# Reordering a two-image pipeline: corrections behind scans, edge halves a round later, adding stores behind edge copies, wide logs for two more chunks

**Profiler page.** The page is one execution under the profiler, slowest core; times in us unless marked ns, Lnnn a source line. Parts: engine busy times, 40 slices in busy tenths (PEclk is TensorE's granted clock), DMA queues, the critical chain, the costliest instruction groups (busy, mean ns, idle before and its releaser), DMA issues.

```text
span 305.6 us, 4051 instructions; the slowest of 8 cores (301.0 to 305.6 us)
## 1 busy us (share of the span) xinstructions
PE 257.7 (84%) x1260; PEld 135.3 (44%) x1260; DVE 226.2 (74%) x445; ACT 198.5 (65%) x386; POOL 78.2 (26%) x133
## 2 busy tenths in 40 slices
PE   0087999899999999999999997987958678899960
PEld 0065566455555556645545443543523323444420
DVE  2668459558755836567989798989978869999760
ACT  3534243575656667559887768686677978999540
POOL 5934700033120316301232210411020214232210
PEclk9999559999999997999999999999997999999995
DMA  7999920557988163491347567266700639778793
GB/s 220 279 314 279 179 74 6 180 133 189 230 240 254 53 212 95 167 290 46 97 138 155 131 128 196 17 141 136 195 9 11 79 59 174 131 123 125 123 149 114
DMA packets 25138, 44.85 MB, mean 147 GB/s; under 512 B 5850, under 2 KB 19640, under 8 KB 25117
## 3 DMA queue, kind: packets, MB, share of 16 engines
q1 hardware_dynamic: 20109, 33.53, 37.8%
q0 software_dynamic: 5008, 11.07, 23.8%
HBM read 13.46 MB, written 19.45 MB: 108 GB/s over the span
## 4 chain that ended last, share of the span: by engine, by line
PE 29%; DVE 27%; issue 16%; DMA 11%; SPq 9%; ACT 5%; POOL 1%; DVEq 0%; ACTq 0%; POOLq 0%
PE ps_md L1434 21%; DVE sums L1230 7%; DMA stg<-in_xP 5%; SPq L643 4%; DMA edge<-sums 4%; DVE sums L1207 3%; DMA sh<-hl 2%; DVE hl L1230 2%; SPq L591 2%; PE ps_p L1377 2%; SPq L649 2%; DVE w L1266 1%; PE ps_md L1338 1%; DVE xin L1278 1%; DVE edge L1259 1%
## 5 line engine op out<-in xcount | busy, mean ns | idle before, releaser
L1434 PE MATMUL ps_md<-hl,w 128*128 128x448 f16 (+1 forms) x378 | 80.0, 356 | 1.4 <-DVE w L1165 1.4
L1434 PE MATMUL ps_md<-sh,w 128*128 128x448 f16 (+3 forms) x294 | 63.5, 355 | 2.0 <-ACT x L887 2.0
L591 POOL DMA_DIRECT2D sh<-hl x84 | 40.4, 492 | 90.3 <-PE ps_md L1434 74.9
L1434 PEld LDWEIGHTS ps_md<-hl,w 128*128 128x128 f16 x378 | 37.0, 99 | 38.0 <-DVE w L1165 2.7
L1434 PEld LDWEIGHTS ps_md<-sh,w 128*128 128x128 f16 (+1 forms) x294 | 28.5, 98 | 28.9 <-ACT x L887 2.6
L887 ACT ACTIVATE x<-ps_md,yb 128x448 f32<-128x448 f32 x42 | 26.4, 628 | 21.8 <-PE ps_md L1434 16.1
L1327 PE MATMUL ps_md<-sums,cst 128*128 128x448 f32 x60 | 27.6, 564 | 5.1 <-ACT stg L928 3.1
L1010 DVE BATCH_NORM_STATS2 st<-xin 128x6 f32<-128x448 f32 x27 | 15.1, 614 | 15.3 <-DMA xin<-in_xP 15.3
L1230 DVE TENSOR_TENSOR_SCAN sums<-xq 128x464 f32<-128x464 f32 x24 | 25.2, 1105 | 0.4 <-ACT xq L902 0.4
L892 ACT ACTIVATE squared<-x 128x448 bf16<-128x448 f32 x42 | 24.2, 577 | 1.3
L902 ACT ACTIVATE xq<-x,nb,rs 128x448 f32<-128x448 f32 x30 | 20.5, 747 | 0.0
(11 more groups left out here) (203 smaller groups left out, 448.6 us busy)
## 6 DMA issues: line engine op xcount, KB each, us to landing
out_xP<-x SPq DMA_DIRECT2D x13, 703.5 KB, 5.1
xin<-in_xP SPq DMA_DIRECT2D x9, 672.0 KB, 6.6
sh<-hl SPq DMA_DIRECT2D x84, 56.0 KB, 2.5
out_xP<-w POOLq DMA_DIRECT2D x5, 703.5 KB, 7.4
out_xP<-xin POOLq DMA_DIRECT2D x4, 703.5 KB, 7.3
out_xP<-stg POOLq DMA_DIRECT2D x4, 703.5 KB, 7.1
sums<-in_xP SPq DMA_DIRECT2D x4, 672.0 KB, 12.9
hl<-stg SPq DMA_DIRECT2D x3, 672.0 KB, 7.4
```

The lines of the kernel that those rows point to most:

```text
L591: eng.dma_start(sh[row:row + EACH, SLOT[c], parts, 2:2 + CPX], hl[place:P:SHIFT_PERIOD, tiles, src_parts, a:a + CPX]).then_inc(ready[SLOT[ ...
L1434: last = nc.tensor.matmul(ps_m[m % 2][:, 0:CPX + e], w16[0:k_rows, i, f, wpart, n * P:(n + 1) * P], rhs, start=(t == 0), stop=(t == len(te ...
```

**Timings so far.**

| what | value |
|---|---|
| time, median of 3 runs | 324.6 us (323.76 to 325.21) |
| time of the profiled execution | 307.44 us |
| its span, slowest of 8 cores | 305.6 us |
| TensorE busy | 257.7 us (84%) |
| VectorE busy | 226.2 us (74%) |
| ScalarE busy | 198.5 us (65%) |
| GpSimd busy | 78.2 us (26%) |
| granted TensorE clock, cores | 0.954 to 0.975 |

**Reference program.**

```python
def _L1_conv_ref(x):                       # WINDOW = (1, 5, 20)
    s = box_sum(box_sum(x, 1, w0), 2, w1)  # 5 wide along the image row
    num = box_sum(s * s, 3, w2)            # 20 wide over the channels
    d = box_sum(box_sum(box_sum(x * x, 1, w0), 2, w1), 3, w2)
...
    denum = d * norm[None, :, :, None]
    return jnp.nan_to_num(num / denum, nan=FILL)

# x is (16, 56, 56, 384) f32; _gn is a group norm over 32 groups
x = x + _L0_conv_ref(_gn(x), ...)   # shifted x @ w_h, x @ w_c, gates from their mean, then @ w_p
x = x + _L1_conv_ref(_gn(x))
```

**Patch.** In the overlapped rounds "fix" moves directly behind "window", "edge" of a chunk moves from the end of its own round into the next one, ScalarE's "ssq" moves behind the second projection, and the adding store becomes a word of its own ("add") behind the "edges" copies. In the last round the chunks END-1 and END of image 0 go through the wide form (dens, nums, logs, ratio), which before only image 1's chunks did. The very last chunk's den goes into the banks ps_m[0], ps_p and ps_m[1], and the own-channel products of its first two tiles are issued as "ahead", before the numerators of the chunk before it.

```diff
--- before.py
+++ after.py
@@ -181,6 +181,8 @@
     READS = ((0, 1, 2, 3, 4, 5, 6), (6, 5, 4, 0, 1, 2, 3))
     STAGED = (4, 5, 6)
     END = CHUNKS - 1
+    LAST = CHUNKS * B - 1
+    WIDE = END - 1
     EDGES, EDGE_N = edge_rows(C)
     LOWROW = P // 2
     EDGE_K = LOWROW + EDGE_N
@@ -515,6 +517,18 @@
         s_out = sem("last_out_written")
         s_last = sem("last_out_stored")
 
+        def den_bank(done, n):
+
+            if done == LAST:
+                return (ps_m[0], ps_p, ps_m[1])[n][:, 0:CPX]
+            return (ps_dens[:, n, :] if done >= WIDE else ps_den[(KT * done + n) % 2])[:, 0:CPX]
+
+        def logged(done, n):
+
+            if done < WIDE:
+                return KT * done + n
+            return KT * WIDE + done - WIDE + (n if done == LAST else min(n, 1))
+
         def wait(eng, s, value):
 
             if value > 0:
@@ -536,26 +550,26 @@
         ROUND_BOTH = (
             "staged moments1 fold:0 fold:1 gather norm1 fold:2 fold:3 fold:4 fold:5 clear square:0 fix:0 project:0.0 keep:0.0 "
             "ssq:0 energy:0 project:0.1 keep:0.1 edges:0 low:0 square:1 fix:1 project:0.2 keep:0.2 ssq:1 energy:1 edge:0 "
-            "edges:1 low:1 window:0@2 project:1.0 keep:1.0 project:1.1 keep:1.1 project:1.2 keep:1.2 window:1@2 edge:1",
+            "edges:1 low:1 window:0@2 project:1.0 keep:1.0 project:1.1 keep:1.1 project:1.2 keep:1.2 window:1@2",
         ) + tuple(
-            f"tile:{c}.0 tile:{c}.1 tile:{c}.2 window:{c + 2} square:{c + 2} quotient:{c}.0 quotient:{c}.1 quotient:{c}.2 "
-            f"project:{c + 2}.0 keep:{c + 2}.0 fix:{c + 2} ssq:{c + 2} project:{c + 2}.1 energy:{c + 2} keep:{c + 2}.1 "
-            f"edges:{c + 2} project:{c + 2}.2 keep:{c + 2}.2 "
-            + f"low:{c + 2} " + (f"window:{END} square:{END} " if c == END - 3 else "")
-            + f"window:{c + 2}@2 edge:{c + 2}" for c in range(END - 2)) + (
-            f"project:{END}.0 keep:{END}.0 fix:{END} ssq:{END} project:{END}.1 energy:{END} keep:{END}.1 edges:{END} "
-            f"project:{END}.2 keep:{END}.2",)
+            f"tile:{c}.0 tile:{c}.1 tile:{c}.2 window:{c + 2} fix:{c + 2} square:{c + 2} quotient:{c}.0 quotient:{c}.1 "
+            f"quotient:{c}.2 edge:{c + 1} project:{c + 2}.0 keep:{c + 2}.0 project:{c + 2}.1 keep:{c + 2}.1 ssq:{c + 2} energy:{c + 2} "
+            f"edges:{c + 2} project:{c + 2}.2 keep:{c + 2}.2 add:{c} low:{c + 2} "
+            + (f"window:{c + 2}@2" if c < END - 3 else f"window:{END} fix:{END} square:{END}")
+            for c in range(END - 2)) + (
+            f"project:{END}.0 keep:{END}.0 energy:{END} project:{END}.1 keep:{END}.1 ssq:{END} window:{END - 1}@2 "
+            f"project:{END}.2 keep:{END}.2 edge:{END - 1} edges:{END}",)
 
         A, Z = END - 2, END - 1
         ROUND_LAST = (
             f"moments1 tile:{A}.0@1 quotient:{A}.0@1 tile:{A}.1@1 gather norm1 fix:0 square:0 quotient:{A}.1@1 "
-            f"tile:{A}.2@1 ssq:0 energy:0 edge:{END}@1 quotient:{A}.2@1 edges:0 tile:{Z}.0@1 square:1 fix:1 "
-            f"tile:{Z}.1@1 quotient:{Z}.0@1 window:{END} quotient:{Z}.1@1 tile:{Z}.2@1 edge:0 quotient:{Z}.2@1 ssq:1 "
-            f"energy:1 edges:1 tile:{END}.0@1 quotient:{END}.0@1 tile:{END}.1@1 quotient:{END}.1@1 tile:{END}.2@1 "
-            f"quotient:{END}.2@1 fix:2 square:2",
-        ) + tuple(f"dens:{c} nums:{c} logs:{c} energy:{c + 2} edge:{c + 1} ssq:{c + 2} edges:{c + 2} ratio:{c} "
+            f"tile:{A}.2@1 ssq:0 energy:0 edges:0 quotient:{A}.2@1 edge:{END}@1 add:{A}@1 dens:{Z}@1 nums:{Z}@1 square:1 "
+            f"logs:{Z}@1 fix:1 window:{END} ratio:{Z}@1 edge:0 ssq:1 energy:1 edges:1 add:{Z}@1 dens:{END}@1 nums:{END}@1 "
+            f"logs:{END}@1 ratio:{END}@1 add:{END}@1 fix:2 square:2",
+        ) + tuple(f"dens:{c} " + (f"ahead:{END} " if c == END - 1 else "")
+                  + f"nums:{c} logs:{c} energy:{c + 2} edge:{c + 1} ssq:{c + 2} edges:{c + 2} ratio:{c} add:{c} "
                   f"fix:{c + 3} square:{c + 3}" for c in range(CHUNKS))
-        BY_CHUNK = ("low", "square", "window", "fix", "ssq", "energy", "edges", "edge", "tile", "quotient", "dens", "nums", "logs", "ratio")
+        BY_CHUNK = ("add", "ahead", "low", "square", "window", "fix", "ssq", "energy", "edges", "edge", "tile", "quotient", "dens", "nums", "logs", "ratio")
 
         def items(words, i):
             for word in " ".join(words).split():
@@ -694,7 +708,7 @@
                 elif what == "edges":
 
                     copy_edges(sp, i, c, EDGES if i < B else EDGES[0::2], s_e)
-                elif what == "ratio" and c == CHUNKS - 1:
+                elif what == "ratio" and CHUNKS * (i - 1) + c == LAST:
 
                     for kt in range(KT):
                         sp.wait_ge(s_out, kt + 1)
@@ -745,20 +759,14 @@
                     pool.wait_ge(s_stc, 16 * len(STAGED))
                     for r in ratios:
                         clear_pads(r, s_rz)
-                elif what == "quotient" and n == KT - 1:
+                elif what == "edges" and i == B:
+
+                    copy_edges(pool, i, c, EDGES[1::2], s_ep)
+                elif what == "add" and CHUNKS * (i - 1) + c < LAST:
 
                     done = CHUNKS * (i - 1) + c
                     pool.wait_ge(s_rat, KT * (done + 1))
                     pool.wait_ge(s_st[c], 16 * i)
-                    pool.dma_start(out_v[i - 1, c], ratio(done), accum_op=ALU.add).then_inc(s_acc[done % len(ratios)], 16)
-                elif what == "edges" and i == B:
-
-                    copy_edges(pool, i, c, EDGES[1::2], s_ep)
-                elif what == "ratio" and c < CHUNKS - 1:
-
-                    done = CHUNKS * (i - 1) + c
-                    pool.wait_ge(s_st[c], 16 * i)
-                    pool.wait_ge(s_rat, GM + KT * (c + 1))
                     pool.dma_start(out_v[i - 1, c], ratio(done), accum_op=ALU.add).then_inc(s_acc[done % len(ratios)], 16)
                 elif what == "read" and i < 0:
 
@@ -925,7 +933,7 @@
                             act.wait_ge(s_rz, len(ratios) * 2)
                         wait(act, s_acc[done % len(ratios)], 16 * (done // len(ratios)))
                     r = ratio_tile(done, n)
-                    nc.scalar.activation(r, pixels(ps_den[m % 2][:, 0:CPX]), ACT.Ln, bias=tinyc[:, :],
+                    nc.scalar.activation(r, pixels(den_bank(done, n)), ACT.Ln, bias=tinyc[:, :],
                                          scale=float(WINDOW_W)).then_inc(s_ln, 1)
                     act.wait_ge(s_ln, m + 1)
                     nc.scalar.activation(r, r, ACT.Exp, scale=-1.0).then_inc(s_rec, 1)
@@ -934,20 +942,20 @@
 
                     done = CHUNKS * (i - 1) + c
                     act.wait_ge(s_acc[done % len(ratios)], 16 * (done // len(ratios)))
-                    if c == CHUNKS - 1:
+                    if done == LAST:
                         for n in range(KT):
                             r = ratio_tile(done, n)
                             act.wait_ge(s_den, KT * done + n + 1)
-                            nc.scalar.activation(r, pixels(ps_dens[:, n, 0:CPX]), ACT.Ln, bias=tinyc[:, :],
+                            nc.scalar.activation(r, pixels(den_bank(done, n)), ACT.Ln, bias=tinyc[:, :],
                                                  scale=float(WINDOW_W)).then_inc(s_ln, 1)
-                            act.wait_ge(s_ln, GM + c + n + 1)
+                            act.wait_ge(s_ln, logged(done, n + 1))
                             nc.scalar.activation(r, r, ACT.Exp, scale=-1.0).then_inc(s_rec, 1)
                         return
                     act.wait_ge(s_den, KT * (done + 1))
                     r = ratio_all(done)
                     nc.scalar.activation(r, all_pixels(ps_dens), ACT.Ln, bias=tinyc[:, :],
                                          scale=float(WINDOW_W)).then_inc(s_ln, 1)
-                    act.wait_ge(s_ln, GM + c + 1)
+                    act.wait_ge(s_ln, logged(done, KT))
                     nc.scalar.activation(r, r, ACT.Exp, scale=-1.0).then_inc(s_rec, 1)
 
             act.wait_ge(s_zero, 3)
@@ -1268,17 +1276,18 @@
                 elif what == "ratio":
 
                     done = CHUNKS * (i - 1) + c
-                    dve.wait_ge(s_num, KT * (done + 1 if c < CHUNKS - 1 else done))
-                    dve.wait_ge(s_rec, GM + c + (1 if c < CHUNKS - 1 else 0))
+                    if done < LAST:
+                        dve.wait_ge(s_num, KT * (done + 1))
+                        dve.wait_ge(s_rec, logged(done, KT))
                     for n in range(KT):
-                        if c == CHUNKS - 1:
+                        if done == LAST:
                             dve.wait_ge(s_num, KT * done + n + 1)
-                            dve.wait_ge(s_rec, GM + c + n + 1)
+                            dve.wait_ge(s_rec, logged(done, n + 1))
                         r = ratio_tile(done, n)
                         nc.vector.scalar_tensor_tensor(r, pixels(ps_num[n][:, 0:CPX]), TINY, r, ALU.add,
```

(47 more changed lines are left out.)

**After the run.** New time over old: 1.0088, so slower.

| | kernel before | changed kernel |
|---|---|---|
| executions compared | 306.84 to 308.98 us | 309.04 to 311.58 us |
| ratio to before, 95% interval | | 1.0088 (1.0049 to 1.0128) |
| profiled execution: time, span of slowest core | 307.44, 305.6 us | 310.07, 308.2 us |
| granted TensorE clock, cores | 0.954 to 0.975 | 0.937 to 0.956 |

The change makes the kernel 0.9% slower.

A forecast was written before the change was run, and what follows sets the result against it. In the overlapped rounds VectorE (36.69 of 40 us) and TensorE (37.55) were taken as nearly full, TensorE capping the gain. Terms 3.5 + 2 + 0.5 + 0.5 = 6.5 us took 324.6 to about 318 us, range 313.5 to 323.

The forecast's parts named there:

- The edge copy has a whole round to land: Overlapped rounds: VectorE's 5.2 us edge-copy wait goes, 3.5 us booked; 2 us more before the second image's statistics.
- Wide logs leave only 0.5 us of the 3.74 us wait: Last round: wide logs use all three den banks with little overlap, so only 0.5 us gain is booked.
- The adding store no longer sits ahead of the edge copies in GpSimd's queue: Last round, GpSimd's queue: the 3.74 us wait for edge copies should go; 0.5 us of it booked.
- The steady chunks of image 1 stay as they are: Image 1's steady chunks: no change claimed, with VectorE full.
- 0.5 us at the end: Last den, 3.46 us ScalarE wait: products ahead save 1.6 us matmul, delay numerators 0.8 us; 0.5 us booked.
- The rival way to a slower kernel: TensorE already fills the rounds, wide logs add about 2 us for each of two chunks: about 327.5 us; slower 0.07.

**Why the prediction was wrong.**

**The main cause.** The prediction was 318 us against 324.6, 2% faster, and the kernel became 0.9% slower. The change moves adding stores of 703 KB each onto copies that an engine waits for, at two places. With only these two stores moved in the changed kernel, the time from image 0's statistics to VectorE's end fell from 168.9 to 159.5 us, where the kernel before needs 167.4; two executions of that kernel took 299.93 and 301.54 us beside 307.5 to 309.94 for the kernel before. So the change carries a gain of about 8 us (167.4 - 159.5 = 7.9) and a loss of 9.4 (168.9 - 159.5).

**Place one, the last chunk's projection.** SyncE copies shifted rows for image 1's last projection while GpSimd's store of image 0's chunk 3 goes out. In the slowest core of either kernel this store moved from 3.0 us behind the last of these copies to 0.4 us ahead of it. On the seven cores with the loss the last copy, which landed in 2.3 to 2.5 us before, now takes 5.4 to 7.4 us. TensorE stops for 5.0 to 6.0 us on seven of eight cores where it had stopped for up to 2.3, and it restarts at the 1.2 GHz level, seven matmuls in 2.77 us where they took 1.50. With that store alone held back the last copies landed in 2.3 to 2.8 us, the stop fell to at most 1.95 us, and the kernel took 0.9963 of the time before (0.9934 to 0.9992).

**Place two, image 1's third chunk.** The new place of the store of image 0's last chunk but one, behind the edge copies of image 1's second chunk in GpSimd's queue, made it wait for sums that it does not need, so that two stores left 0.6 us apart and a third soon after. Edge copies landed in 9.1 us, not in about 3, VectorE waited for them up to 5.2 us, and the time from image 1's first quotient to VectorE's end rose from 39.2 to 43.6 us. With that store alone put directly behind its quotient the stretch took 38.8 us, and the kernel 0.9919 of the time before (0.9894 to 0.9944). The Trainium skill, "DMA: Bandwidth & Descriptors", section "Issuing engines are not separate DMA queues", says that DMAs started by the sync and the gpsimd engine run on the same 16 DMA engines and interleave; the trace agrees, as GpSimd's stores changed the landing of SyncE's copies from 2.5 to 9.1 us.

**Step by step.**
- The edge copy has a whole round to land, 3.5 us gained in the rounds and 2 us before image 1's statistics: right, where the stop is absent. From image 0's statistics to image 1's it took 101.0 us before and 95.7 with the two stores moved, 5.3 us against 5.5 booked. VectorE's wait for the edge copies fell from 5.2 to 0.1 us, and ScalarE's two waits for the corrections (8.5 and 4.64 us) and TensorE's for the logs (2.9 us) to 0.0.
- Wide logs leave only 0.5 us of the 3.74 us wait: too low. From image 1's statistics to its first quotient it was 27.3 us before and 25.8 after the change, 1.5 us, and 2.3 with both stores moved. VectorE does wait for the wide exponential, 1.69 us once, but that is less than the wait it replaces.
- The adding store no longer sits ahead of the edge copies in GpSimd's queue: this is the step that failed. It was priced as a benefit in the order of issue, and the 3.74 us wait that it was to remove did go. That the same store then waits behind these copies for sums it has no use for, and then shares the DMA engines with the next store and the next copies, was not priced at all. The same blind spot is in the step that moves the edge subtraction a round later: it was priced by VectorE's wait alone, and not that with the subtraction (1.20 us and a wait of 1.25) out from ahead of the quotient, the store behind the quotient leaves 6.4 and not 8.6 us behind the first of SyncE's shifted copies, and meets the last of them.
- The steady chunks of image 1 stay as they are: wrong as the change stands, with 43.6 us from image 1's first quotient to the end of VectorE's work and not 39.2, and right once the store stands elsewhere (38.8).
- 0.5 us at the end: the size fits, as with the stores apart that stretch is 38.8 us against 39.2, but no run shows that it comes from the products done ahead. ScalarE's wait for the last den, from which it was worked out, is as long as before (3.40 and 3.46 us).
- The rival way to a slower kernel was a TensorE that already fills the rounds, and wide logs that cost 2 us a chunk. The kernel did become slower, but neither took part: the rounds were shorter, and the wide logs gained.

The 324.6 us that the sum started from was itself 17 us above the profiled execution's 307.44. The forecast noted the gap and still argued from the larger number, so its range of 313.5 to 323 us lay above the times that are compared here, 306.84 to 308.98 us before and 309.04 to 311.58 us after. The 6.5 us of the forecast, taken off 307.44 us, are about 301 us, close to what the kernel with the two stores moved took.

**What stays open.** Why SyncE issues its ten shifted copies in 7.1 us on one core and in up to 8.9 us on others, which decides how far the last one falls behind the store; the store of chunk 2, which the change also delays, by about 6 us, is a candidate that no run moved. With the first loss removed alone, the second grew by 1.9 to 2.2 us, also for an unknown reason. Which DMA engines hold which part of the copies was not looked into.

**What to carry to other kernels.**

A large store is not free because nothing waits for it: list what else is on the DMA engines until it lands (7 to 8 us for a store here, up to 13.7 where they met), and ask of each such copy who waits for it. When words are reordered, look at what each one newly waits behind in its own queue, since a store held up for a reason that is not its own leaves together with the next one. When work moves across the instruction that releases a store, check again its distance to the copies of the other queues: here 3.0 us behind the last copy became 0.4 us ahead of it.

**What the runs showed of the hardware.**

- The place of a copy against one store decided its time: a shifted copy (28 or 56 KB) issued between 0.5 us ahead of a 703 KB adding store and 0.1 us behind it landed in 2.3 to 2.6 us (cores 0 and 6 of the changed kernel), and the last copy, where it was issued 0.4 to 1.6 us behind the store, in 5.4 to 7.4 us (seven cores).
- Edge copies of 33 to 36 KB, issued by SyncE and GpSimd behind two 703 KB adding stores 0.6 us apart, took 9.1 us to land; with the stores 6.4 us apart they took 2.5 us. The stores themselves took 9.7, 9.8 and 13.7 us against some 7.3.
- A stop of TensorE of 5.98 us was followed by matmuls at nearly twice their time (2.77 against 1.50 us for seven), a stop of 1.89 us by none (1.49 us). The length of the stop is not all of it: with the shifted copies issued first and the second store moved, a stop of 2.13 us on one core was followed by seven matmuls in 2.80 us and one of 2.25 us on another by seven in 1.50. The cost of a late copy is then the wait and the slow stretch: core 0 of the changed kernel, without the stop, was 4.0 to 4.7 us ahead of the others from image 0's statistics to image 1's.
